# A graph network's closing stage: inverse root by Newton steps on VectorE, own rows from a contiguous second store, two groups a chunk weighted by ScalarE

## The chip, the cores and the metric

The program runs on one core of a Trainium2 chip. The metric is the device time of one execution in microseconds (us), lower is better. The core's engines are TensorE (PE in the rows), VectorE (DVE), ScalarE (ACT), GpSimd (POOL) and SyncE (SP, which here only issues DMAs and waits). Each runs its own program in order, and they meet at semaphores.

## The reference, cut to what matters

Three layers run one after the other on 128 samples of 128 tokens: a convolutional tokenizer, an attention block with an MLP, and a mixture of four experts whose gates come from a graph attention over 262,144 edges. All 16,384 (sample, token) pairs are nodes. Only the gates and the mixing are touched by the change:

```
# num, den, e_max: sums and the maximum over the edges that end at a node (from earlier stages)
e     = leaky_relu(a_src[src] + a_dst[dst])          # with a loop edge node -> node
alpha = exp(e - e_max[dst]) / (denom[dst] + 1e-16)
agg   = segment_sum(h[src] * alpha) + b_gat          # 16 numbers a node
mu    = agg.mean(-1);  var = ((agg - mu) ** 2).mean(-1)
scores = ((agg - mu) * rsqrt(var + 1e-5) * gamma + beta).reshape(M, 4, 4).mean(1)
top 2 of the 4 scores, w = softmax of these two
out   = h + sum over experts of w[expert] * expert_output[expert]   # 64 numbers a node
```

## The kernel before, in words

The program is a sequence of stages, each a block of per-engine programs, with a barrier of all engines between two blocks. The stages are: tokenizer and sort of the edges; attention (which also writes a table row for each node); graph (gathers rows for all edges, scans them, and runs the experts on TensorE); and the closing stage `mix_experts`. A sample is one column of the tiles and a token one of the 128 partitions.

**Where the table rows come from.** In the attention stage, `table_group` (`tabg`) holds, for a group of GB = 8 samples, 24 numbers a node: 20 for `node_src` (4 source scores, 16 features) and 4 for `node_dst` (destination scores). SP stores both (L765 to L768), in runs of 20 and of 4 numbers, for 16 groups. VectorE waits for these stores before it fills the same buffer again two groups later (L1281, in front of L1282). At the stage's end SP waits until every store has landed (L783).

**The closing stage** works in five chunks of 24, 32, 32, 24 and 16 samples (`CUTS`), which are called chunk 0 to chunk 4 here. They hold 3, 4, 4, 3 and 2 groups of 8 samples. For each chunk:

- POOL fetches one row of 24 numbers for every node, by one indirect DMA a sample (L2153, 128 of them in all), from `edge_state` into `segment_rows`. These are the sums over a node's edges.
- SP loads own rows, own destination scores and three small vectors at the very start (L1982 to L1985), and for each chunk the tokens and the expert outputs (L1989, L1990), the latter two a chunk after the other's fetches have landed.
- DVE computes the gates (`gates`): L2040 to L2044 need the own rows, L2046 needs the chunk's fetched rows, and so on to the variance (L2082). The inverse root is one `pow` on POOL (L2161), which stands in POOL's order between fetches: after the first 14 fetches of the next chunk (`MEANWHILE`). DVE goes on at L2086 and ends the gates with L2117; L2124 tells ACT that they are ready.
- DVE mixes the experts group by group (`mix`): multiply by the gates (L2022), add the experts in two steps (L2024, L2026), add to the tokens (L2028). For the chunk's last group ACT does the multiplication, in 32 instructions (L2140), and DVE does the three additions of that group (a "weighted" mix) only in the next chunk, between the variance and the wait for the `pow`.
- SP stores each finished group (L1993).

Both sides of this order are written out by hand; nothing schedules it.

Of the kernel before, what the change touches and what calls it, by code (L numbers as in the profile page):

```python
# [20 lines left out]
LAT = 64  # L21
# [582 lines left out]
def attention(nc, d, planes, ordered, srci, ranks):  # L604
# [4 lines left out]
    with ctx:  # L609
# [120 lines left out]
        def _(sp):  # L730
# [23 lines left out]
            def step(s, par, a, b, c):  # L754
# [4 lines left out]
                if c:  # L759
# [6 lines left out]
                    for name, cut in (("node_src", slice(0, 20)), ("node_dst", slice(20, 24))):  # L766
                        sp.dma_start(d[name].rearrange("(b t) c -> t b c", t=128)[:, bass.ds(g * GB, GB), :], tabg[par][:, :, cut])\
                          .then_inc(S(f"table_out{par}"), 16)  # L768

# [12 lines left out]
            for par in range(2):  # L782
                sp.wait_ge(S(f"table_out{par}"), 32 * (G // 2))  # L783
                sp.wait_ge(S(f"h_out{par}"), 16 * (G // 2))
# [368 lines left out]
        def _(dve):  # L1153
# [50 lines left out]
            def step(s, par, a, b_, c):  # L1204
# [74 lines left out]
                if c:  # L1279
                    dve.wait_ge(S("table_ps"), C + 1)  # L1280
                    after(dve, S(f"table_out{par}"), 16 * (C - par))  # L1281
# [674 lines left out]
def mix_experts(nc, d, end_i, count):  # L1956
# [4 lines left out]
    with ctx:  # L1961
# [7 lines left out]
        own = n.sb("own_row", [128, B, CH])  # L1969
        dst = n.sb("own_dst_scores", [128, B, HEADS])  # L1970
# [5 lines left out]
        con = n.sb("minus_half_each", [128, 1, B])  # L1976
        block = ctx.enter_context(nc.Block())
        by_head = lambda a: a.rearrange("p b (h e) -> p b h e", e=EXPERTS)

        @block.sync  # L1980
        def _(sp):
            sp.dma_start(own[:, :, :], d["node_src"].rearrange("(b t) c -> t b c", t=128)).then_inc(S("rows_in"), 16)  # L1982
            sp.dma_start(dst[:, :, :], d["node_dst"].rearrange("(b t) c -> t b c", t=128)).then_inc(S("rows_in"), 16)
# [15 lines left out]
        def last_group(b):  # L1999

            return b.stop // GB - 1

        @block.vector
        def _(dve):
# [7 lines left out]
            def ready():  # L2012

                dve.wait_ge(S("node"), count_ops[0])

# [14 lines left out]
            def gates(q, b):  # L2030
# [10 lines left out]
                dve.wait_ge(S("rows_in"), 16 * 5)  # L2041
# [40 lines left out]
                v.tensor_scalar(var, var, 1.0 / 16, EPS, ALU.mult, ALU.add).then_inc(S("variance"), 1)  # L2082
                if q:
                    mix(last_group(chunks[q - 1]), weighted=True)
                dve.wait_ge(S("rstd"), q + 1)
# [33 lines left out]
            for q, b in enumerate(chunks):  # L2119
                gates(q, b)  # L2120
# [4 lines left out]
                for g in range(b.start // GB, last_group(b)):  # L2125
                    mix(g)
            mix(last_group(chunks[-1]), weighted=True)

        @block.scalar
        def _(act):  # L2130
            for q, b in enumerate(chunks):
# [6 lines left out]
                for sample in range(last_group(b) * GB, b.stop):  # L2138
                    for ex in range(EXPERTS):
                        m = act.activation(y[:, sample, ex, :], y[:, sample, ex, :], ACT.Identity, scale=top[:, sample, ex:ex + 1])  # L2140
                m.then_inc(S(f"mixed{last_group(b)}"), 1)

        @block.gpsimd
        def _(pool):
            pool.memset(con[:, 0, :], -0.5).then_inc(S("pow_constant"), 1)
            pool.wait_ge(S("pow_constant"), 1)

            MEANWHILE = 14

            def fetch(q, first, last=B):  # L2150

                for b in range(chunks[q].start, chunks[q].stop)[first:last]:
                    pool.indirect_dma_start(seg[:, b, :], None, d["edge_state"], bass.IndirectOffsetOnAxis(ap=end_i[:, b:b + 1], axis=0))\  # L2153
                        .then_inc(S(f"ends{q}"), 16)

            fetch(0, 0)
            for q, b in enumerate(chunks):
                if q + 1 < len(chunks):
                    fetch(q + 1, 0, MEANWHILE)
                pool.wait_ge(S("variance"), q + 1)  # L2160
                nc.gpsimd.tensor_tensor(one[:, 3, b], one[:, 2, b], con[:, 0, b], ALU.pow).then_inc(S("rstd"), 1)  # L2161
                if q + 1 < len(chunks):
                    fetch(q + 1, MEANWHILE)

# [82 lines left out]
```

## Time and profile before

| | us |
|---|---|
| median of 3 timed runs (lowest, highest) | 3803.49 (3803.45, 3811.44) |
| the profiled execution's own time | 3808.4 |
| its span in the profile | 3806.5 |
| DVE busy over the span | 2559.7 (67%) |
| POOL busy over the span | 2655.9 (70%) |
| PE busy over the span | 3064.5 (81%) |
| closing stage, first fetch to last DVE instruction | 3563.21 to 3803.51 |

The busy shares are averages over stages with different limits. In the closing stage PE does nothing at all, so the 81% say nothing about it. The stage's own rows, further down, show what ends last. Matmul ends are modelled, and POOL's durations are rough.

### The profile page before, as it was taken

What the parts mean: (1) busy time and instruction counts of PE and PEld (TensorE: products, weight loads), DVE (VectorE), ACT (ScalarE), POOL (GpSimd) and SP (SyncE); (2) the same over time, 40 slices, a digit from 0 to 9 for tenths busy, and PEclk for the clock granted to TensorE, in tenths of its full rate; (3) what the DMA queues carried; (4) which work ended last, traced back from release to release, by engine and by line L of the source; (5) the groups of instructions that cost most, each with busy time, mean ns of one, the idle gap of its engine ahead of it and who ended that gap; (6) DMA issues with size and microseconds to landing.
All of it is one profiled execution on the core that took longest, in us unless ns stands there. A gap on an engine that the chain in (4) does not pass through costs nothing. (4 is left out here: it accounts for less than half of the span.)

```text
span 3806.5 us, 43902 instructions
## 1 busy us (share of the span) xinstructions
PE 3064.5 (81%) x13746; PEld 2372.4 (62%) x13746; DVE 2559.7 (67%) x5178; ACT 1925.2 (51%) x5472; POOL 2655.9 (70%) x2356
## 2 busy tenths in 40 slices
PE   5899989898755777886699999999999999998000
PEld 4677767676544545654577777777777777777000
DVE  5798686767743555554456777787777777777367
ACT  3666666566413444544355555555555555554012
POOL 3577777777437765776677777777777777777474
PEclk9999999899856888887899999999999999999555
DMA  2000000011121211210222333323333233331633
GB/s 95 9 23 20 22 27 15 21 32 29 39 85 39 40 39 33 34 26 17 76 55 53 83 84 80 84 69 80 76 84 83 66 83 85 84 82 36 147 105 75
DMA packets 176063, 220.37 MB, mean 58 GB/s; under 512 B 112467, under 2 KB 142610, under 8 KB 167922
## 3 DMA queue, kind: packets, MB, share of 16 engines
q10 hardware_dynamic: 23184, 121.65, 9.1%
q1 hardware_dynamic: 99106, 76.64, 7.4%
q0 software_dynamic: 53568, 19.73, 5.5%
q8 instruction: 82, 1.34, 0.1%
q14 instruction: 123, 1.01, 0.1%
HBM read 128.40 MB, written 71.06 MB: 52 GB/s over the span
## 5 line engine op out<-in xcount | busy, mean ns | idle before, releaser
L1526 POOL DMA_INDIRECT gathered<-scratch_node_src,gather_index x1280 | 1253.9, 980 | 404.9 <-issue 389.8
L1588 PE MATMUL rows_ps<-table_plane,window_hot 128*128 128x512 f32 x6144 | 1484.2, 400 | 29.8 <-ACT quarter_rows L1693 22.5
L1588 PEld LDWEIGHTS rows_ps<-table_plane,window_hot 128*128 128x128 f32 x6144 | 1151.1, 189 | 357.8 <-issue 62.8
L389 PE MATMUL conv_out<-conv_in,w_conv 128*128 128x512 f32 x3600 | 900.7, 413 | 152.9 <-DVE conv_in L194 98.7
L389 PEld LDWEIGHTS conv_out<-conv_in,w_conv 128*128 128x128 f32 x3600 | 703.2, 196 | 349.6 <-issue 127.0
L1640 ACT ACTIVATE near_squared<-source_rows,window_rows 128x256 f32<-128x256 f32 x768 | 348.4, 502 | 457.6 <-PE rows_ps L1588 455.7
L1774 DVE TENSOR_SCALAR window_hot<-source_rows,window_rows 128x256 fp32r<-128x256 f32 x768 | 250.8, 368 | 300.8 <-PE rows_ps L1588 298.7
L1789 DVE COPY_PREDICATED rows_ps<-window_bits,rows_ps 128x512 f32<-128x512 int32 (+1 forms) x768 | 427.6, 557 | 17.9 <-PE rows_ps L1588 4.7
L226 DVE TENSOR_TENSOR keys<-keys 128x1024 f32<-128x1024 f32 x232 | 335.5, 1487 | 40.4 <-DMA keys<-keys 37.5
L1643 ACT ACTIVATE window_hot<-near_squared,one_column 128x512 fp32r<-128x512 f32 x384 | 277.8, 723 | 12.5
L480 ACT ACTIVATE relu<-relu,stat 128x128 f32<-128x128 f32 (+1 forms) x384 | 158.5, 503 | 169.2 <-POOL stat L551 169.2
L1693 ACT ACTIVATE quarter_rows<-rows_ps 128x256 f32<-128x256 f32 x384 | 146.7, 382 | 157.2 <-DVE rows_ps L1789 147.1
L221 DVE TENSOR_TENSOR keys<-keys 128x512 f32<-128x512 f32 x220 | 189.5, 922 | 1.4
L562 POOL TENSOR_TENSOR relu<-relu,ln_gain 128x1024 f32<-128x1024 f32 (+1 forms) x48 | 144.9, 3020 | 65.2 <-ACT relu L480 64.6
L471 ACT ACTIVATE act_dump<-relu,stat 128x128 bf16<-128x128 f32 (+1 forms) x384 | 155.4, 408 | 48.2 <-POOL stat L539 48.2
L2153 POOL DMA_INDIRECT segment_rows<-scratch_edge_state,end_index x128 | 140.4, 1097 | 38.7 <-issue 38.2
L1074 POOL DMA_INDIRECT edge_blocks<-scratch_sorted_keys,block_of_node x128 | 130.6, 1021 | 44.1 <-issue 33.6
L549 POOL TENSOR_TENSOR stat<-stat,minus_half 128x8 f32<-128x8 f32 x64 | 136.3, 2130 | 5.0
L1871 DVE TENSOR_TENSOR_SCAN state<-rescale_and_weight,state,weighted 128x64 f32<-128x64 f32 x512 | 139.5, 356 | 0.1
L545 POOL TENSOR_TENSOR stat<-stat,inverse_width 128x8 f32<-128x8 f32 x64 | 37.3, 583 | 146.3 <-ACT act_dump L471 146.0
L1653 ACT ACTIVATE expert_hidden<-expert_hidden_ps,b_expert 128x512 f32<-128x512 f32 x128 | 81.0, 684 | 114.2 <-PE expert_hidden_ps L1567 114.1
L1804 DVE COPY_PREDICATED quarter_rows<-window_bits,quarter_rows 128x768 f32<-128x768 int32 (+2 forms) x192 | 129.1, 672 | 4.8 <-ACT quarter_rows L1693 0.4
(336 smaller groups left out, 4380.9 us busy)
## 6 DMA issues: line engine op xcount, KB each, us to landing
source_rows<-scratch_src_rows ACTq DMA_DIRECT2D x32, 1536.0 KB, 7.6
scratch_edge_state<-state ACTq DMA_DIRECT2D x32, 768.0 KB
gathered<-scratch_node_src,gather_index POOLq DMA_INDIRECT x1280
scratch_expert_out<-expert_out ACTq DMA_DIRECT2D x16, 1024.0 KB, 3.9
ring<-gathered SPq DMA_DIRECT2D x32, 400.0 KB, 2.9
x_raw<-in_x_dram ACTq DMA_DIRECT2D x16, 768.0 KB, 4.2
scratch_res<-normed ACTq DMA_DIRECT2D x16, 512.0 KB, 2.7
res_group<-scratch_res SPq DMA_DIRECT2D x16, 512.0 KB
```

Source lines behind the costliest of these rows:

```text
L221: did(nc.vector.tensor_tensor(b[:, up, h], a[:, up, 0], a[:, up, 1], ALU.min if up == h else ALU.max))
L226: did(nc.vector.tensor_tensor(b[:, h], a[:, 0], a[:, 1], ALU.max if h else ALU.min))
L389: m = nc.tensor.matmul(out[:, bank, :].rearrange("p (b j) -> p b j", j=J), wt(a), src[par][:, b, :, dd, kh:kh + J], start=(i == 0 and q == ...
L471: o = act.activation(dump[k][:, b, :], src[:, b, :], ACT.Square, bias=stat[k][:, 1, b:b + 1], accum_out=stat[k][:, 2, b:b + 1])
L480: o = act.activation(src[:, b, :], src[:, b, :], ACT.Identity, scale=stat[k][:, 4, b:b + 1], bias=stat[k][:, 5, b:b + 1])
L1526: pool.indirect_dma_start(stage[par][:, f, :], None, d["node_src"], off(ap=idx[par][:, f:f + 1], axis=0))\
L1588: m = mm(gps[b % 2][:, t, :], pick_hot[b % 2][:, k, 128 * t:128 * t + 128], planes[plane][:, k, :, :].rearrange("p h c -> p (h c)"), start ...
L1640: m = act.activation(near[b % 2][:, k, :], src_row[c % 2][:, 128 * BT * b:128 * BT * (b + 1)], ACT.Square, bias=lo_of[:, 1, 2 + k:3 + k])
L1643: act.activation(pick_hot[b % 2][:, 2:4, :], near[b % 2][:, :, :], ACT.Relu, scale=-1.0, bias=one_col[:, :]).then_inc(S("hot_near"), 1)
L1693: act.activation(quarter[:, BT * b:BT * (b + 1), :], gps[b % 2][:, :, 0:128], ACT.Copy).then_inc(S("quarter"), 1)
L1774: m = v.tensor_scalar(pick_hot[b % 2][:, k, :], row_of, lo_of[:, 0, k:k + 1], None, ALU.is_equal)
L1789: v.copy_predicated(rows[:, :, 0:w], mask, rows[:, :, w:2 * w]).then_inc(S("halved"), 1)
```

## The change

It does three things in the closing stage, the second of which also adds an instruction to the attention stage.

1. The inverse root moves from POOL to DVE. A new function `rsqrt` takes the variance's bits, shifts them by one, subtracts them from a constant and makes three Newton steps: 12 instructions on a tile of 128 x (samples of the chunk), each waiting for the one before. POOL's program is then the 128 fetches and nothing else.
2. SP stores each group's 24 numbers a second time, in the order of `table_group`, to a new array `node_rows`. The closing stage loads own rows and destination scores from it in one DMA. The waits for table stores count three DMAs for a group where they counted two.
3. ACT multiplies the last two groups of a chunk of three or four, and the last group of the chunk of two. Their additions on DVE now come before the next chunk's gates.

```diff
@@ attention stage, SP
                     for name, cut in (("node_src", slice(0, 20)), ("node_dst", slice(20, 24))):
                         sp.dma_start(d[name].rearrange("(b t) c -> t b c", t=128)[:, bass.ds(g * GB, GB), :], tabg[par][:, :, cut])\
                           .then_inc(S(f"table_out{par}"), 16)
+                    sp.dma_start(d["node_rows"][:, bass.ds(g * GB * 24, GB * 24)], tabg[par][:, :, :].rearrange("p b c -> p (b c)")).then_inc(S(f"table_out{par}"), 16)
@@ attention stage, DVE
-                    after(dve, S(f"table_out{par}"), 16 * (C - par))
+                    after(dve, S(f"table_out{par}"), 24 * (C - par))
@@ closing stage
-        own = n.sb("own_row", [128, B, CH])
-        dst = n.sb("own_dst_scores", [128, B, HEADS])
+        rows24 = n.sb("own_rows", [128, B, CH + HEADS])
+        own, dst = rows24[:, :, 0:CH], rows24[:, :, CH:]
+        by_act = [[g for g in range(b.start // GB, b.stop // GB)][-2 if b.stop - b.start > 2 * GB else -1:] for b in chunks]
-            sp.dma_start(own[:, :, :], d["node_src"].rearrange("(b t) c -> t b c", t=128)).then_inc(S("rows_in"), 16)
-            sp.dma_start(dst[:, :, :], d["node_dst"].rearrange("(b t) c -> t b c", t=128)).then_inc(S("rows_in"), 16)
+            sp.dma_start(rows24[:, :, :], d["node_rows"].rearrange("t (b c) -> t b c", c=CH + HEADS)).then_inc(S("rows_in"), 16)
@@ closing stage, DVE
+            def rsqrt(to, x, whole, part):
+                did(v.tensor_scalar(whole.bitcast(I32), x.bitcast(I32), 1, None, ALU.logical_shift_right))
+                ready()
+                did(v.tensor_copy(part, whole.bitcast(I32)))
+                ready()
+                did(v.tensor_scalar(to.bitcast(I32), part, -1.0, float(0x5F3759DF), ALU.mult, ALU.add))
+                ready()
+                for _ in range(3):
+                    did(v.tensor_tensor(part, to, to, ALU.mult))
+                    ready()
+                    did(v.scalar_tensor_tensor(part, part, -0.5, x, ALU.mult, ALU.mult))
+                    ready()
+                    did(v.scalar_tensor_tensor(to, part, 1.5, to, ALU.add, ALU.mult))
+                    ready()
-                v.tensor_scalar(var, var, 1.0 / 16, EPS, ALU.mult, ALU.add).then_inc(S("variance"), 1)
-                if q:
-                    mix(last_group(chunks[q - 1]), weighted=True)
-                dve.wait_ge(S("rstd"), q + 1)
+                did(v.tensor_scalar(var, var, 1.0 / 16, EPS, ALU.mult, ALU.add))
+                ready()
+                rsqrt(rstd, var, pen, mean)
             for q, b in enumerate(chunks):
+                if q:
+                    for g in by_act[q - 1]:
+                        mix(g, weighted=True)
                 gates(q, b)
...
-                for g in range(b.start // GB, last_group(b)):
+                for g in range(b.start // GB, by_act[q][0]):
                     mix(g)
-            mix(last_group(chunks[-1]), weighted=True)
+            for g in by_act[-1]:
+                mix(g, weighted=True)
@@ closing stage, ACT
-                for sample in range(last_group(b) * GB, b.stop):
-                    for ex in range(EXPERTS):
-                        m = act.activation(y[:, sample, ex, :], y[:, sample, ex, :], ACT.Identity, scale=top[:, sample, ex:ex + 1])
-                m.then_inc(S(f"mixed{last_group(b)}"), 1)
+                for g in by_act[q]:
+                    for sample in range(g * GB, (g + 1) * GB):
+                        for ex in range(EXPERTS):
+                            m = act.activation(y[:, sample, ex, :], y[:, sample, ex, :], ACT.Identity, scale=top[:, sample, ex:ex + 1])
+                    m.then_inc(S(f"mixed{g}"), 1)
@@ closing stage, POOL
-            fetch(0, 0)
-            for q, b in enumerate(chunks):
-                if q + 1 < len(chunks):
-                    fetch(q + 1, 0, MEANWHILE)
-                pool.wait_ge(S("variance"), q + 1)
-                nc.gpsimd.tensor_tensor(one[:, 3, b], one[:, 2, b], con[:, 0, b], ALU.pow).then_inc(S("rstd"), 1)
-                if q + 1 < len(chunks):
-                    fetch(q + 1, MEANWHILE)
+            for q, b in enumerate(chunks):
+                for k in range(b.start, b.stop):
+                    pool.indirect_dma_start(seg[:, k, :], None, d["edge_state"], bass.IndirectOffsetOnAxis(ap=end_i[:, k:k + 1], axis=0))\
+                        .then_inc(S(f"ends{q}"), 16)
```

The order of the instructions moves at two places. The first is POOL in the closing stage, whose program before was this (`segment_rows` are the fetches, `of_each_node` the `pow`):

```order
L2145 MEMSET minus_half_each 128x128
L2153 DMA segment_rows<-scratch_edge_state,end_index 128x24 x38
L2161 TENSOR_TENSOR of_each_node<-of_each_node,minus_half_each 128x24
L2153 DMA segment_rows<-scratch_edge_state,end_index 128x24 x32
L2161 TENSOR_TENSOR of_each_node<-of_each_node,minus_half_each 128x32
L2153 DMA segment_rows<-scratch_edge_state,end_index 128x24 x32
L2161 TENSOR_TENSOR of_each_node<-of_each_node,minus_half_each 128x32
L2153 DMA segment_rows<-scratch_edge_state,end_index 128x24 x24
L2161 TENSOR_TENSOR of_each_node<-of_each_node,minus_half_each 128x24
L2153 DMA segment_rows<-scratch_edge_state,end_index 128x24 x2
L2161 TENSOR_TENSOR of_each_node<-of_each_node,minus_half_each 128x16
```

After the change its whole program is `L2163 DMA segment_rows<-scratch_edge_state,end_index 128x24 x128`. The five `pow` and the memset are gone.

The second place is DVE where a chunk of 32 samples has its variance. Before, the three additions of the previous chunk's last group stand there, between the variance (L2082) and the first use of the inverse root (L2086):

```order
L2080 TENSOR_REDUCE of_each_node<-own_row 128x32
L2082 TENSOR_SCALAR of_each_node<-of_each_node 128x32
L2024 TENSOR_TENSOR expert_outputs<-expert_outputs 128x8x128
L2026 TENSOR_TENSOR expert_outputs<-expert_outputs 128x8x64
L2028 TENSOR_TENSOR tokens<-tokens,expert_outputs 128x512
L2086 TENSOR_TENSOR segment_rows<-segment_rows,of_each_node 128x32x16
```

And now, in the changed file's lines (L2094 is the variance, L2014 to L2025 the new function, whose last three rows stand three times, L2097 the first use):

```order
L2094 TENSOR_SCALAR of_each_node<-of_each_node 128x32
L2014 TENSOR_SCALAR of_each_node<-of_each_node 128x32
L2016 CAST of_each_node<-of_each_node 128x32
L2018 TENSOR_SCALAR of_each_node<-of_each_node 128x32
L2021 TENSOR_TENSOR of_each_node<-of_each_node 128x32
L2023 SCALAR_TENSOR_TENSOR of_each_node<-of_each_node 128x32
L2025 SCALAR_TENSOR_TENSOR of_each_node<-of_each_node 128x32
```

The additions of the previous chunk have moved ahead of the gates: after the gates and two full mixes of a chunk of four groups there now come two weighted mixes (L2036, L2038, L2040) in a row, and only then the next chunk's first row (L2052):

```order
L2040 TENSOR_TENSOR tokens<-tokens,expert_outputs 128x512
L2036 TENSOR_TENSOR expert_outputs<-expert_outputs 128x8x128
L2038 TENSOR_TENSOR expert_outputs<-expert_outputs 128x8x64
L2040 TENSOR_TENSOR tokens<-tokens,expert_outputs 128x512
L2036 TENSOR_TENSOR expert_outputs<-expert_outputs 128x8x128
L2038 TENSOR_TENSOR expert_outputs<-expert_outputs 128x8x64
L2040 TENSOR_TENSOR tokens<-tokens,expert_outputs 128x512
L2052 TENSOR_SCALAR of_each_node<-edge_count 128x24
```

## Rows read from the trace of the kernel before

**Rows 1.** Chain of waits, its last part: start us, us, what

```profile
3711.83 5.46 POOL of_each_node L2161
...
3761.24 21.73 issue
```

**Rows 2.** Waits of DVE over the whole span: total us, times, longest us

```profile
DVE segment_rows L2086 <- POOL of_each_node L2161: 33.4, 5, 10.1
DVE loop_score L2042 <- DMA gain_shift_bias<-in_score_bias_dram: 28.1, 1, 28.1
```

**Rows 3.** Windows, POOL alone: us, busy (instructions), clock, DMA share, GB/s

```profile
3563.21:3592.89 29.68, 22.67 (x24) 0.50 1.29 102
3593.19:3610.80 17.61, 13.64 (x14) 0.50 0.93 374
3615.22:3659.54 44.32, 34.88 (x32) 0.50 0.37 128
3665.21:3711.81 46.60, 37.14 (x32) 0.50 0.29 93
```

**Rows 4.** Timeline of POOL, closing stage: start, us, engine, line, operation [idle before]

```profile
3591.95 0.94 POOL L2153 DMA_INDIRECT segment_rows<-scratch_edge_state,end_index  x1 [0.30 <-issue]
...
3623.17 2.36 POOL L2153 DMA_INDIRECT segment_rows<-scratch_edge_state,end_index  x1 [0.30 <-issue]
...
3692.07 0.95 POOL L2153 DMA_INDIRECT segment_rows<-scratch_edge_state,end_index  x1 [0.30 <-issue]
```

**Rows 5.** Timeline of DVE, closing stage, from chunk 0 on

```profile
3601.00 0.26 DVE L2046 TENSOR_TENSOR edge_and_loop_weight<-segment_rows,of_each_node 128x96 f32<-128x96 f32 x1 [9.59 <-DMA segment_rows<-scratch_edge_state,end_index]
...
3694.46 0.29 DVE L2046 TENSOR_TENSOR edge_and_loop_weight<-segment_rows,of_each_node 128x128 f32<-128x128 f32 x1 [5.42 <-DMA segment_rows<-scratch_edge_state,end_index]
...
3704.54 1.22 DVE L2024 TENSOR_TENSOR expert_outputs<-expert_outputs 128x1024 f32<-128x1024 f32 x1
...
3717.32 0.69 DVE L2086 TENSOR_TENSOR segment_rows<-segment_rows,of_each_node 128x512 f32<-128x512 f32 x1 [10.11 <-POOL of_each_node L2161]
...
3725.85 2.29 DVE L2022 TENSOR_TENSOR expert_outputs<-expert_outputs,max_score 128x2048 f32<-128x2048 f32 x1
...
3730.77 2.29 DVE L2022 TENSOR_TENSOR expert_outputs<-expert_outputs,max_score 128x2048 f32<-128x2048 f32 x1
...
3749.54 1.22 DVE L2024 TENSOR_TENSOR expert_outputs<-expert_outputs 128x1024 f32<-128x1024 f32 x1
...
3758.54 0.56 DVE L2086 TENSOR_TENSOR segment_rows<-segment_rows,of_each_node 128x384 f32<-128x384 f32 x1 [6.33 <-POOL of_each_node L2161]
...
3782.84 1.22 DVE L2024 TENSOR_TENSOR expert_outputs<-expert_outputs 128x1024 f32<-128x1024 f32 x1
...
3786.89 0.42 DVE L2086 TENSOR_TENSOR segment_rows<-segment_rows,of_each_node 128x256 f32<-128x256 f32 x1 [1.38 <-POOL of_each_node L2161]
...
3800.83 1.23 DVE L2024 TENSOR_TENSOR expert_outputs<-expert_outputs 128x1024 f32<-128x1024 f32 x1 [2.91 <-ACT expert_outputs L2140]
...
3802.82 0.69 DVE L2028 TENSOR_TENSOR tokens<-tokens,expert_outputs 128x512 f32<-128x512 f32 x1
```

**Rows 6.** Groups by form, closing stage: busy us, mean ns | idle before

```profile
L2102 DVE TENSOR_TENSOR own_row<-loop_score 128x32 f32<-128x32 f32 x32 | 4.2, 222 | 0.1
L2044 DVE SCALAR_TENSOR_TENSOR loop_score<-loop_score 128x128 f32<-128x128 f32 x2 | 0.6, 292 | 0.1
L2074 DVE TENSOR_SCALAR of_each_node<-of_each_node 128x32 f32<-128x32 f32 x2 | 0.4, 181 | 0.1
```

**Rows 7.** Timeline of ACT, closing stage, chunk 2

```profile
3725.98 7.75 ACT L2140 ACTIVATE expert_outputs<-expert_outputs,max_score 128x64 f32<-128x64 f32 x32 [1.61 <-DVE of_each_node L2124]
```

**Rows 8.** Timeline of SP, start of the closing stage

```profile
3563.40 11.73 SPq L1983 DMA_DIRECT2D own_dst_scores<-scratch_node_dst  x1
```

**Rows 9.** SP's own waits over the whole span

```profile
SPq L762 <- DVE h_new L1260: 357.7, 14, 30.9
SPq L783 <- DMA scratch_node_dst<-table_group: 3.8, 1, 3.8
```

More of the change, by code:

```diff
@@ L782, in _ @@
             for par in range(2):
-                sp.wait_ge(S(f"table_out{par}"), 32 * (G // 2))
+                sp.wait_ge(S(f"table_out{par}"), 48 * (G // 2))
                 sp.wait_ge(S(f"h_out{par}"), 16 * (G // 2))
@@ L1975, in mix_experts @@
         one = n.sb("of_each_node", [128, 4, B])
-        con = n.sb("minus_half_each", [128, 1, B])
         block = ctx.enter_context(nc.Block())
+        by_act = [[g for g in range(b.start // GB, b.stop // GB)][-2 if b.stop - b.start > 2 * GB else -1:] for b in chunks]
         by_head = lambda a: a.rearrange("p b (h e) -> p b h e", e=EXPERTS)
@@ L1997, in group @@
             return slice(g * GB, (g + 1) * GB)
-        def last_group(b):
-            return b.stop // GB - 1
         @block.vector
@@ L2040, in gates @@
                 did(v.tensor_scalar(pen, count[:, b], 0.0, NEG, ALU.is_equal, ALU.mult))
-                dve.wait_ge(S("rows_in"), 16 * 5)
+                dve.wait_ge(S("rows_in"), 16 * 4)
                 did(v.tensor_tensor(loop[:, b, :], own[:, b, 0:4], dst[:, b, :], ALU.add))
@@ L2143, in _ @@
         @block.gpsimd
         def _(pool):
[L2145 to L2153, printed above, removed]
-                        .then_inc(S(f"ends{q}"), 16)
@@ L2166, in program @@
 def program(nc, d):
     for name, shape in (("res", (T, B, 2 * J)), ("h2", (128, B * LAT)), ("zT", (128, G * GB // 2 * 128)), ("node_src", (NODES, CH)), ("node_dst", (NODES, HEADS)),
-                        ("dst_at_start", (EDGES, HEADS)), ("edge_state", (EDGES, CH + HEADS)), ("expert_out", (128, B, EXPERTS * LAT)), ("src_rows", (EP, 128)), ("sorted_keys", (EDGES,))):
+                        ("dst_at_start", (EDGES, HEADS)), ("edge_state", (EDGES, CH + HEADS)), ("node_rows", (128, B * (CH + HEADS))), ("expert_out", (128, B, EXPERTS * LAT)), ("src_rows", (EP, 128)), ("sorted_keys", (EDGES,))):
```

## The prediction, as recorded before the changed kernel ran

> **What bounds the kernel now.** I read the chain of waits first. Its end says that the closing stage is two things in a row: POOL's fetches, with the `pow` between them, up to 3761, then a stretch that the chain calls "issue" for 21.73 us [rows 1]. That stretch is not idle: DVE works all through it, on chunk 3's second half, its mixes and chunk 4's first half. So the chain has followed POOL where DVE was the one that was late. I therefore read the waits of DVE next. It waits 33.4 us for the `pow`, in five waits, and 28.1 us once for the own rows and vectors [rows 2]. Third, POOL by windows and by timeline: how fast do the fetches go, and what stops them [rows 3, 4]. Last, DVE's timeline, which gives the length of each piece of a chunk [rows 5].
>
> POOL: the first 24 fetches, with DVE idle beside them, take 29.68 us, so one starts every 1.25 us. Fetches 25 to 38 take 17.61 us where 13 x 1.25 + 0.94 = 17.19 were due, 0.4 us over. Fetches 39 to 70 take 44.32 us and 71 to 102 take 46.60 us, where 31 x 1.25 + 0.94 = 39.7 were due: 4.6 and 6.9 us over [rows 3]. The excess stands where DVE works: one fetch took 2.36 us beside a multiplication of a mix [rows 4]. Between the windows POOL stands still for fetching: 3615.22 - 3610.80 = 4.4 us and 3665.21 - 3659.54 = 5.7 us, each 0.3 more than the usual gap, so 4.1 and 5.4 us for a `pow` [rows 3].
>
> **Part 1, the inverse root moves.** Two terms.
>
> Term A, the fetches come earlier. Chunk 2 is the one from which DVE never catches up again, as shown below, so I follow its last fetch, number 88. It starts at 3692.07, and DVE begins the chunk at 3694.46, 2.4 us later [rows 4, 5]. From 3563.21 to 3692.07 are 128.9 us: 87 x 1.25 = 108.8, two `pow` 9.5, and 10.6 us lost beside DVE. After the change the two `pow` go, and the memset in front of the first fetch too (it starts at about 3562.6, -0.6). Of the 10.6 us I keep 9.1: before, five full mixes stand ahead of fetch 88, now three full ones and four weighted ones, and the two multiplications that are gone cost fetches up to 2.36 - 0.94 = 1.4 us each; the new small instructions give some back. Fetch 88 starts at 3562.6 + 108.8 + 9.1 = 3680.5, DVE begins chunk 2 at 3682.9, which is 11.6 us earlier.
>
> Is DVE free by then? A chunk of 32 takes it 3704.54 - 3694.46 = 10.1 us to the variance, the root, 3725.85 - 3717.32 = 8.5 us to the gates' end [rows 5], and the mixes of part 3: 10.1 + 2.7 + 8.5 + 18.3 = 39.6 us. Chunk 1's last fetch is number 56: 3562.6 + 55 x 1.25 + about 3.2 lost = 3634.6, so DVE starts it at 3637.0 and is done at 3677.1 with the half microsecond of the next chunk's first rows. 5.8 us are to spare. Behind 3682.9, chunk 2 ends at 3722.5, and chunk 3's last fetch (number 112, 24 x 1.25 and about 4 us later, about 3715) is long in. From there the path is DVE and ACT alone.
>
> Term B, behind the start of chunk 2. Between variance and first use of the root stand now 3717.32 - 3704.54 = 12.8, 3758.54 - 3749.54 = 9.0 and 3786.89 - 3782.84 = 4.05 us in chunks 2, 3 and 4, 25.8 us together [rows 5]. These hold the weighted mixes, which move, and the waits for the `pow` of 10.11, 6.33 and 1.38 us. They become the twelve-step root. The trace has no such chain. Its nearest rows: a one-input instruction on 128 x 32 takes 0.18 us, a two-input one 0.22, one of the kind that the Newton steps use 0.29 on 128 x 128 [rows 6]. From below 12 x 0.18 = 2.2 us, from above 12 x (0.29 + 0.04 for the gap) = 4.0. I take the small tiles: 3 x 0.21 + 9 x 0.23 = 2.7 us. Three chunks: 8.1 in place of 25.8, so -17.7 us.
>
> **Part 3, ACT weights two groups, and the additions come first.** A full mix takes 3730.77 - 3725.85 = 4.9 us, and a weighted one 3803.51 - 3800.83 = 2.7 (3803.51 is 3802.82 + 0.69) [rows 5]. ACT starts 0.1 us behind DVE's first multiplication and takes 7.75 us for a group [rows 7], so 15.5 for two. In chunk 2 DVE had three full mixes, 14.8 us, then went on. Now it has two, then waits for ACT's first group (ready at 7.9, no wait), then for its second at 15.6: 15.6 + 2.7 = 18.3 us, 3.5 more. In chunk 3 DVE had two full mixes, 9.8 us. Now it has one, waits from 4.9 to 7.9, adds, waits to 15.6, adds: 18.3, which is 8.5 more. In chunk 4, 4.9 + 2.91 wait + 2.7 is as before. Together +12.0: this part spends what part 1 gives, since DVE has nothing else in its order while ACT works. In chunks 0 and 1 the same wait lies in front of POOL's fetches and costs nothing.
>
> **Part 2, the second store.** Own rows and destination scores come now in runs of 20 and of 4 numbers; SP alone is held 11.73 us by the second of the two DMAs [rows 8], and DVE waits 28.1 us for them [rows 2]. But DVE needs chunk 0's fetched rows in any case, and their last fetch starts at 3591.95; DVE got on at 3601.00, 9.0 us later, where 2.4 us are normal [rows 4, 5]. So the late loads cost DVE some 7 us at the start. That is no term of the sum: chunk 0's DVE work of less than 39.6 us and then chunk 1's fit ahead of chunk 2 even if chunk 0 still began at 3601 (3601 + 39.6 + 39.6 = 3680.2, under 3682.9). It is cover for the sum, worth 0.
>
> Its price is in the attention stage. SP waits 357.7 us in 14 waits, 25.5 us a group, for the next group's output [rows 9], so an added issue of 0.4 us a group is hidden. At the stage's end it isn't: SP waits 3.8 us for the last store there [rows 9], and the third one queues behind it. Between 0 and another 3.8 us; I take 0.5, since its 128 runs are few beside those ahead of it.
>
> **Weighed against the Trainium skill.** The rows show one fetch of 2.36 us beside a multiplication [rows 4], and 14 fetches, seven of them beside the gates' smaller instructions, that lose 0.4 us together [rows 3]. The Trainium skill, SBUF — State Buffer, section "SBUF: two separate sides", states that VectorE and GpSimd share a port pair under an exclusive lock, and that fetch descriptors can't be written while VectorE holds it. By it more DVE work beside the fetches would eat the gain, which is the second rival. The trace agrees for the long instructions alone.
>
> The row shows 28.1 us of waiting for short runs [rows 2]. The Trainium skill, DMA: Bandwidth & Descriptors, section "Specifications", puts the smallest transfer for full rate at 512 bytes, and the old runs are of 80 and 16 bytes. By it the first load gets faster, which is the third rival.
>
> **The sum.** Term A -11.6, term B -17.7, part 3 +12.0, part 2 +0.5: -16.8 us. The profiled execution took 3808.4 us with a span of 3806.5, and would become 3791.6. The timed runs' median, 3803.49, lies 4.9 us below the profiled execution; I take the change off the median: 3803.5 - 16.8 = 3786.7.
>
> **The rivals.** The forecast, a path of DVE and ACT behind chunk 2: 3786.7, own range 3782 to 3793, chance 0.70.
>
> Rival 1, DVE's compressed work shuts the fetches out. In a full mix of 4.9 us three fetches started instead of four, one each 1.64 us. If the 64 fetches behind the first 24 all went so, fetch 88 would start at 3592.6 + 64 x 1.64 = 3697.5, 17 us behind my value, and the time is 3803.8, no change. For it: the 6.9 us lost in a window. Against: small instructions cost little, and multiplications get fewer. Chance 0.12, mostly part of the way, 3793 to 3803.
>
> Rival 2, the early first load carries through. If chunk 0's 7.2 us reached the end: 3779.5. Against: POOL sets the start of chunks 1 and 2. Chance 0.08, since a fetch loss below mine gives the same time.
>
> Rival 3, the Newton chain costs more: 0.3 us more a step than the rows give, as a wait of DVE for another engine does, is 12 x 3 x 0.3 = 10.8 us, 3797.5. Against: between dependent instructions of DVE's own the gap is some 0.04 us (0.1 us idle before two of them, rounded) [rows 6]. Chance 0.07.
>
> Rival 4, slower. The third store holds up the attention stage: DVE refills the buffer only when three stores have landed. It is slower than before once this costs over 16.8 / 16 = 1.05 us a group; at the 3.8 us of the one exposed landing it is 61 us, 3848. For it: the wait stands in DVE's order in front of all later work. Against: two groups lie between store and refill, and DVE has no wait for these stores among its listed ones. Chance 0.03.
>
> That the change does not do what it says has no chance worth a number: POOL's order holds only fetches.
>
> **How the numbers follow.** The open costs, all low: fetches that lose only 0.4 us in 14, some 2.6 instead of 9.1 (-6.5), a root of 2.2 us (-1.5), no price for the store (-0.5), 3778. All high: 6.9 lost in each 32 of 64 (+4.7), a root of 4.0 (+3.9), the full landing (+3.3), 3798.6. Both don't meet at once; the range 3780 to 3797 takes in most of rival 1 and of rival 3. What can be told from no change is 0.2%, 7.6 us, so faster means below 3795.9: the forecast and rival 2 whole, half of rivals 1 and 3: 0.70 + 0.08 + 0.06 + 0.04 = 0.88. Within 0.2% the other halves, 0.09. Slower 0.03.
>
> **What would show it.** POOL's 128 fetches without a gap over 3 us, their last start before 3745; chunk 2's L2058 (L2046 before) near 3683; twelve small DVE instructions in 2.7 us a chunk; in chunks 2 and 3 DVE waits for ACT, some 3 and 5 us, and from chunk 2 on it waits for no fetch; DVE's first wait ends near 3594. It is wrong if DVE waits for fetches in chunk 3 or 4 (rival 1), if a step of the root takes over 0.35 us (rival 3), or if the closing stage starts over 3 us later (rival 4).

## The result, and the profile after

The changed kernel takes 3790.3 us (median of 12 runs, 3779.5 to 3794.6), the kernel before 3805.4 us in the same series (12 runs, 3791.5 to 3814.5). The ratio is 0.9958, interval 0.9947 to 0.997, which is -16 us (-20 to -11). Forecast were -16.8 us and 3786.7.

The profiled execution of the changed kernel has a span of 3778.9 us, 27.6 less than the one before. Only 17.3 of these belong to the change. The closing stage, from POOL's first fetch to DVE's last instruction, is the measure for everything below, since it repeats to 0.3 us: 240.3 us before (3563.21 to 3803.51), and 223.0 us now (3552.91 to 3775.93). Of the rest, 10.1 lie in the attention stage (566.4 us before, 556.3 in this profile) and are chance, as a section below shows.

The waits in the changed kernel's last 240 us (who waited for whom, total, times, longest):

```profile
DVE edge_and_loop_weight L2058 <- DMA segment_rows<-scratch_edge_state,end_index: 32.8, 3, 22.0
DVE expert_outputs L2036 <- ACT expert_outputs L2156: 24.7, 7, 5.0
...
DVE loop_score L2054 <- DMA gain_shift_bias<-in_score_bias_dram: 9.0, 1, 9.0
```

The 33.4 us for the `pow` of [rows 2] are gone. In their place stand 24.7 us for ACT. The wait for the own rows fell from 28.1 to 9.0 us, but right behind it DVE now waits 22.0 us for chunk 0's fetched rows, where it waited 9.6 us before [rows 5].

The timeline of DVE in the changed kernel, with one row at the start of each piece from chunk 2 on (L2058 first use of fetched rows, L2014 first instruction of the root, L2097 its first use, L2034 first mix, L2052 next chunk), answers to [rows 5]:

```profile
3584.02 0.26 DVE L2058 TENSOR_TENSOR edge_and_loop_weight<-segment_rows,of_each_node 128x96 f32<-128x96 f32 x1 [22.05 <-DMA segment_rows<-scratch_edge_state,end_index]
...
3672.62 0.29 DVE L2058 TENSOR_TENSOR edge_and_loop_weight<-segment_rows,of_each_node 128x128 f32<-128x128 f32 x1 [5.42 <-DMA segment_rows<-scratch_edge_state,end_index]
...
3682.82 0.38 DVE L2014 TENSOR_SCALAR of_each_node<-of_each_node 128x32 int32<-128x32 int32 x1
...
3685.70 0.69 DVE L2097 TENSOR_TENSOR segment_rows<-segment_rows,of_each_node 128x512 f32<-128x512 f32 x1
...
3694.27 2.28 DVE L2034 TENSOR_TENSOR expert_outputs<-expert_outputs,max_score 128x2048 f32<-128x2048 f32 x1
...
3709.81 1.23 DVE L2036 TENSOR_TENSOR expert_outputs<-expert_outputs 128x1024 f32<-128x1024 f32 x1 [3.04 <-ACT expert_outputs L2156]
...
3712.41 0.17 DVE L2052 TENSOR_SCALAR of_each_node<-edge_count 128x24 f32<-128x24 f32 x1
...
3721.48 0.18 DVE L2014 TENSOR_SCALAR of_each_node<-of_each_node 128x24 int32<-128x24 int32 x1
...
3724.11 0.56 DVE L2097 TENSOR_TENSOR segment_rows<-segment_rows,of_each_node 128x384 f32<-128x384 f32 x1
...
3731.39 2.28 DVE L2034 TENSOR_TENSOR expert_outputs<-expert_outputs,max_score 128x2048 f32<-128x2048 f32 x1
...
3739.28 1.23 DVE L2036 TENSOR_TENSOR expert_outputs<-expert_outputs 128x1024 f32<-128x1024 f32 x1 [2.90 <-ACT expert_outputs L2156]
...
3746.92 1.23 DVE L2036 TENSOR_TENSOR expert_outputs<-expert_outputs 128x1024 f32<-128x1024 f32 x1 [4.95 <-ACT expert_outputs L2156]
...
3749.51 0.17 DVE L2052 TENSOR_SCALAR of_each_node<-edge_count 128x16 f32<-128x16 f32 x1
```

The root takes 3685.70 - 3682.82 = 2.9 us in chunk 2 and 2.6 in chunk 3. From L2034 to L2052 the mixes take 18.1 us in both. The last wait for fetched rows is the one in front of chunk 2. From there DVE waits for nothing but ACT, here and, for 0.5 us or less, within the gates.

The chain of waits of the changed kernel says the same in six rows (start, us, what):

```profile
3670.21 2.39 DMA segment_rows<-scratch_edge_state,end_index
...
3694.40 15.39 ACT expert_outputs L2156 x64
3709.81 1.24 DVE expert_outputs L2036
...
3731.51 15.38 ACT expert_outputs L2156 x64
3746.92 1.24 DVE expert_outputs L2036
...
3773.25 1.24 DVE expert_outputs L2036
```

Before, the chain followed POOL to its last fetch [rows 1]. Now it leaves POOL at fetch 88, and ACT's two 15.4 us stretches stand on it.

### The profile page after: what moved, and what is told of

Same layout as the page of the kernel before. It is cut to its first block and busy times, and to the rows that moved or that the text cites. A ratio compares the mean times of both kernels' runs of the same rounds, so it can differ in the third digit from the quotient of the medians.

```text
span 3778.9 us, 44094 instructions
## 1 busy us (share of the span) xinstructions
PE 3053.8 (81%) x13746; PEld 2368.3 (63%) x13746; DVE 2559.2 (68%) x5234; ACT 1956.8 (52%) x5600; POOL 2627.7 (70%) x2350
## 3 DMA queue, kind: packets, MB, share of 16 engines
q8 instruction: 83, 1.36, 0.2%
## 5 line engine op out<-in xcount | busy, mean ns | idle before, releaser
L1644 ACT ACTIVATE window_hot<-near_squared,one_column 128x512 fp32r<-128x512 f32 x384 | 277.6, 723 | 12.5
L2163 POOL DMA_INDIRECT segment_rows<-scratch_edge_state,end_index x128 | 136.4, 1066 | 45.9 <-issue 38.7
L1805 DVE COPY_PREDICATED quarter_rows<-window_bits,quarter_rows 128x768 f32<-128x768 int32 (+2 forms) x192 | 128.9, 671 | 4.8 <-ACT quarter_rows L1694 0.5
```

The costliest lines, as they stand in the source:

```text
L1644: act.activation(pick_hot[b % 2][:, 2:4, :], near[b % 2][:, :, :], ACT.Relu, scale=-1.0, bias=one_col[:, :]).then_inc(S("hot_near"), 1)
L2163: pool.indirect_dma_start(seg[:, k, :], None, d["edge_state"], bass.IndirectOffsetOnAxis(ap=end_i[:, k:k + 1], axis=0))\
```

## The experiments

All closing-stage lengths below are read as above. Chunk starts and fetches are given in us behind the first fetch. In the kernel before, chunk 2 starts at 131.25 and fetch 88 at 128.86; in the changed one, at 119.7 and 117.3. Eight of the eleven experiments were timed in one execution only, so their whole times decide nothing, and the stage's length is what is compared. The three timed more often are the changed kernel again, the cuts, and the cuts with the pieces.

### Part 1 taken back

```diff
-                rsqrt(rstd, var, pen, mean)
+                dve.wait_ge(S("rstd"), q + 1)      # and the five pow between POOL's fetches, as before
```

> The changed kernel with part 1 undone: the inverse root is again one pow on POOL between the fetches, the second store and ACT's two groups stay. I read the closing stage from POOL's first fetch to DVE's last instruction: 240.3 us in the kernel before, 223.0 in the changed one. My theory (part 1 gives the whole gain, part 3 costs): chunk 2 begins as late as before, its mixes take 3.5 us more, chunk 3's start moves and is partly absorbed by the wait for the pow, chunk 3's mixes take 8.5 us more: about 248.7 us, slower than before. Rival (a share of the gain comes from parts 2 and 3, by an earlier first load and four multiplications fewer on DVE): below 240 us, about 230.

Closing stage 243.8 us: 3.5 more than before and 20.8 more than the changed kernel. So parts 2 and 3 without part 1 are a loss, as my theory has it and the rival doesn't. My number was 4.9 us too high. DVE still waits 43.5 us for the `pow`:

```profile
DVE segment_rows L2097 <- POOL of_each_node L2177: 43.5, 5, 12.2
```

That is 10 us more than the 33.4 of [rows 2], since the additions that filled part of the gap stand elsewhere. What I had missed: fetch 88 comes at 126.6 instead of 128.9, since the fetches ahead of it lose 2.2 us less beside DVE. Whether the two multiplications fewer or the earlier loads bring that, this run doesn't tell. It explains 2.2 of the 4.9 us; the rest is open.

### Part 1 alone

```diff
 (the kernel before, with rsqrt on DVE behind the weighted mix, and POOL's program 128 fetches)
-                dve.wait_ge(S("rstd"), q + 1)
+                ready()
+                rsqrt(rstd, var, pen, mean)
```

> The kernel before with part 1 alone: Newton steps on DVE, POOL only fetches, own rows by the two old loads, one group a chunk by ACT with its additions behind the next chunk's variance. My theory: 221.1 us for the closing stage, 1.9 less than the changed kernel (223.0), and the attention stage's end is as before. Rival (parts 2 and 3 carry a share): 229 us or more.

219.75 us, 1.4 less than my number. Part 1 alone gives 20.6 us, 3.3 more than all three parts together. So the gain is part 1's, and the other two take some of it back. Which of them does, the old loads below show: parts 1 and 3 without part 2 come to 224.7 us, so part 3 costs 5.0 us and part 2 gives 1.7 of them back.

### ACT weights one group

```diff
-        by_act = [...][-2 if b.stop - b.start > 2 * GB else -1:]
+        by_act = [...][-1:]
```

> The changed kernel with ACT multiplying one group a chunk, additions still ahead of the next gates. My theory (the wait for ACT's second group costs more than the multiplication it saves): chunk 2's mixes 17.4 instead of 18.3 us, chunk 3's 12.5 instead of 18.3, fetch 88 about 1.2 us later: closing stage 217.3 us. Rival (the second group on ACT pays): DVE has four more multiplications of 2.3 us, 223.0 + 9.1 = 232 us.

217.5 us, as forecast, 5.5 less than with two groups. DVE in chunk 3 now (timeline) does two full mixes and the weighted one without a wait:

```profile
3734.96 2.29 DVE L2034 TENSOR_TENSOR expert_outputs<-expert_outputs,max_score 128x2048 f32<-128x2048 f32 x1
...
3744.78 1.22 DVE L2036 TENSOR_TENSOR expert_outputs<-expert_outputs 128x1024 f32<-128x1024 f32 x1
3747.37 0.17 DVE L2052 TENSOR_SCALAR of_each_node<-edge_count 128x16 f32<-128x16 f32 x1
```

12.4 us from first mix to next chunk instead of 18.1.

### Six Newton steps

```diff
-                for _ in range(3):
+                for _ in range(6):
```

> The changed kernel with six Newton steps instead of three, which doubles the suspected cost of the root; nine more instructions of 0.22 us a chunk, 2.0 us. My theory (from chunk 2 on the path is DVE's, chunks 0 and 1 have some 5 us to spare): three chunks count, closing stage 223.0 + 6.1 = 229.1 us. Rival (DVE is the path throughout): five chunks, 233.2 us. Second rival (the steps lie beside a wait for fetches): 223 us.

229.3 us, 6.3 more. Chunk 2 starts 0.3 us later, and each of the chunks 2, 3 and 4 is some 2 us longer. Only three of the five chunks count, so from chunk 2 on DVE's own chain sets the end, and in chunks 0 and 1 the root is nearly free. One instruction of a step costs what small tiles cost, 0.19 us for 128x32 and 0.03 behind it (groups by form: busy, mean ns | idle before):

```profile
L2021 DVE TENSOR_TENSOR of_each_node<-of_each_node 128x32 f32<-128x32 f32 x12 | 2.3, 192 | 0.4
```

### The old loads

```diff
-                    sp.dma_start(d["node_rows"][...], tabg[par]...)
-            sp.dma_start(rows24[:, :, :], d["node_rows"]...)
+            sp.dma_start(own[:, :, :], d["node_src"]...)
+            sp.dma_start(dst[:, :, :], d["node_dst"]...)
```

> The changed kernel with part 2 undone: no second store, own rows and destination scores by the two old loads. Chunk 0's first use of fetched rows was 31.1 us behind the first fetch with the new load and 38.0 us with the old ones (newton alone). My theory (POOL sets the start of chunk 2, so the late start is taken up): chunk 0 starts at 38, chunk 1 about 1 us later than 73.8, chunk 2 again at 119.7, closing stage 223.0 us as in the changed kernel; from the last table copy to the first gather 11.3 us instead of 11.8. Rival (the early load carries through): all later starts and the end move by 6.9 us, 229.9 us.

224.7 us, 1.7 more: neither number. Chunk 0 starts at 38.4 instead of 31.1, chunk 1 at 75.6 (+1.8), chunk 2 at 121.4 (+1.7), and the end keeps that. Of 7.3 us at the start 5.6 are taken up and 1.7 are not. At chunk 1 it was DVE that came late: it waited for no rows there, where it had waited 5.3 us. At chunk 2 it was not DVE, as it still waited 5.22 us for the rows:

```profile
3674.79 0.29 DVE L2058 TENSOR_TENSOR edge_and_loop_weight<-segment_rows,of_each_node 128x128 f32<-128x128 f32 x1 [5.22 <-DMA segment_rows<-scratch_edge_state,end_index]
```

It was POOL: fetch 88 started at 119.1 instead of 117.3. The same DVE work beside the fetches costs them more or less, by where it meets them; the experiment with pieces, below, shows how. From the last table copy to the first gather, 10.8 us instead of 11.8, so the second store takes back 1.0 us of these 1.7. This stretch isn't as steady as the closing stage: the three profiles without the second store have 10.8 to 11.3 us, the eight with one of it 11.5 to 12.5, some 0.9 us more in the mean.

### Three stores, and eight

```diff
-                    sp.dma_start(d["node_rows"][...], tabg[par]...).then_inc(S(f"table_out{par}"), 16)
+                    for name in ("node_rows", "node_rows_b", "node_rows_c"):      # eight names in the other run
+                        sp.dma_start(d[name][...], tabg[par]...).then_inc(S(f"table_out{par}"), 16)
```

> The changed kernel with two more copies of the contiguous store for each of the 16 groups, into arrays of their own, all of them waited for: the suspected cost of part 2 three times. My theory (only the exposed end of the attention stage pays): from the last table copy to the first gather 11.8 + 2 x 0.54 = 12.9 us, attention stage from first to last table copy between 556 and 567 us as in all runs so far, closing stage 223.0. Rival (the stores hold the attention stage up in each group, over 1.05 us a store): 2 x 16 x 1.05 = 34 us more in the attention stage, about 597 us.

Closing stage 223.15, table copy to gather 12.8, both as forecast. But the attention stage, from first to last table copy, took 573.2 us, outside the 556 to 567 that I had named, though far from 597. That left the question whether a store costs 0.2 us in each group, so it was asked again with eight. (The pieces, below, have 570.0 us with one second store, so such a length doesn't need three.)

> The changed kernel with eight contiguous stores a group instead of one, seven of them into arrays that nothing reads. With no, one and three such stores the last four groups of the attention stage took 37.6 us each whenever the granted clock there was 0.81. Theory (the stores lie beside 25 us in which SP waits, and the stage's length goes by the granted clock): groups of 37.6 us or less again, attention stage at most 575 us; from the last table copy to the first gather 11.8 + 7 x 0.5 = 15.3 us; closing stage 223.1. Rival (stores cost the stage in every group, as 573.2 us with three of them may say: 0.2 us a store and group): 566 + 7 x 3.4 = 590 us, groups of 39 us.

The attention stage took 566.45 us, as in the kernel before (566.43). The exposed end is 13.3 us, less than the 15.3 that I had; seven more stores cost 1.5 us there. The same two groups of the stage in windows (us, PE busy, PEld, DVE, ACT, POOL, granted clock, DMA share, GB/s), first with eight stores:

```profile
1666.65:1704.24 37.59, 31.02 (x162) 21.60 (x161) 20.22 (x43) 18.34 (x44) 27.56 (x25) 0.82 0.22 39
1704.24:1741.82 37.58, 31.02 (x161) 21.65 (x160) 20.18 (x43) 18.34 (x44) 27.54 (x25) 0.82 0.21 38
```

and with no second store at all (part 1 alone):

```profile
1664.89:1702.47 37.58, 31.02 (x162) 21.76 (x161) 20.12 (x42) 18.35 (x44) 27.56 (x25) 0.82 0.08 18
1702.47:1740.04 37.57, 31.01 (x161) 21.73 (x159) 20.09 (x42) 18.35 (x44) 27.55 (x24) 0.82 0.08 17
```

The DMA share goes from 0.08 to 0.22 and the group takes the same 37.58 us. Seven more stores hold up neither the group nor the stage, so the fourth rival falls. The granted clock of 0.82 is a mean: in the first window of the run without the store it stands at 1.00 (2.4 GHz) for some stretches and at 0.50 (1.2 GHz) for others.

### The changed kernel again

> The changed kernel itself once more, with a second profile beside the others on one chip. My theory (the attention stage's 556.3 us in its first profile, against 566.4 before, is chance of that execution, since kernels with and without the second store showed 563.2, 566.5, 563.2 and 566.4): closing stage 223.0 us again, and an attention stage of 563 to 567 us with 7 chances in 10. Timed ratio to before 0.9956 from the closing stage alone (-17.3 + 0.5 us). Rival (the change shortens the attention stage by 10 us): 556 us again and a ratio of 0.993.

Closing stage 223.2 us, attention stage 566.6 us: the 556.3 us of the first profile were chance. The timed ratio is 0.9971 (0.9958 to 0.9984), -11 us (-16 to -6), against -16 us (-20 to -11) the first time. The closing stage and the stage's end give -16.8 us in both. That lies inside the first interval and 0.8 us outside the second, so of the two timings the first agrees with the trace and the second is lower than it. The two intervals overlap between -16 and -11 us, and no profile shows a cost that would take the difference; it stays open.

What does vary is seen in the attention stage's group before the last ones. In the first profile of the changed kernel:

```profile
1663.20:1699.30 36.10, 29.16 (x162) 21.88 (x161) 20.55 (x44) 18.35 (x44) 29.02 (x26) 0.86 0.10 21
1699.30:1733.70 34.40, 29.36 (x156) 20.80 (x155) 19.23 (x42) 18.35 (x44) 26.12 (x23) 0.85 0.10 22
```

With a granted clock of 0.86 and 0.85 in the mean, where the rows above have 0.82, the same matmuls keep PE busy 29.2 instead of 31.0 us and the group takes 36.1 or 34.4 us instead of 37.6. That the clock goes with the length is shown; what grants more of it in one execution than in another is not. Over 16 groups the stage came out between 556 and 573 us in 13 profiles, with and without the second store. That is as much as this change gives, and why the closing stage was read alone.

### Other cuts

```diff
-        CUTS = [0, 24, 56, 88, 112, B]
+        CUTS = [0, 24, 56, 80, 104, B]
-        by_act = [...][-2 if b.stop - b.start > 2 * GB else -1:]
+        by_act = [...][-1:]
```

> One group a chunk by ACT, and chunks of 24, 32, 24, 24, 24 samples instead of 24, 32, 32, 24, 16. My theory (with one group on ACT, DVE catches up with the fetches, so that the last fetch and one chunk's work behind it end the kernel): fetches end near 178 us, the last chunk is 12 + 2.7 us of gates plus 12.5 us of mixes behind that, closing stage 210.6 us, 12.4 less than the changed kernel, timed ratio to the kernel before about 0.9925. Rival (DVE is the limit whatever the cuts): as one group with the old cuts, 217.5 us, ratio 0.994; a larger last chunk then costs, up to 223 us.

210.25 us, as forecast, and 7.3 less than one group by ACT with the old cuts. Timed it is 3775.8 us, ratio 0.993 (0.9913 to 0.9947). DVE waits for fetched rows in three chunks, the last one included (2.3 us), so POOL's last fetch and one chunk behind it set the end.

### Multiplications in four pieces

```diff
-                    v.tensor_tensor(y[:, b], y[:, b], top[:, b, :]..., ALU.mult).then_inc(done, 1)
+                    for k in range(4):
+                        two = slice(g * GB + 2 * k, g * GB + 2 * k + 2)
+                        i = v.tensor_tensor(y[:, two], y[:, two], top[:, two, :]..., ALU.mult)
```

> The changed kernel with each of DVE's multiplications of a mix (128x2048, 2.28 us) cut into four of 128x512. In the traces so far a fetch that starts inside such a multiplication ends 0.83 us after the multiplication's end, whenever it started: 2.36, 2.78 and 1.90 us long for starts 0.74, 0.32 and 1.2 us into it. Theory (the fetch is shut out until the instruction ends): with pieces of some 0.6 us three stretched fetches ahead of fetch 88 lose about 0.4 us each instead of 1.4, fetch 88 starts 3 us earlier, at 114.4 behind the first, chunk 2 too, and the closing stage is 220.1 us, since the slightly longer mixes lie beside ACT's groups. Rival (fetch and multiplication share bandwidth): the loss stays, 223.1 us.

219.3 us, 3.7 less than the changed kernel and 0.8 less than my number; chunk 2 starts at 116.0 instead of 119.7. The two timelines at the first mix, POOL's fetch beside DVE's multiplication. The changed kernel:

```profile
3602.07 0.94 POOL L2163 DMA_INDIRECT segment_rows<-scratch_edge_state,end_index  x1 [0.30 <-issue]
3603.32 2.36 POOL L2163 DMA_INDIRECT segment_rows<-scratch_edge_state,end_index  x1 [0.30 <-issue]
...
3602.57 2.28 DVE L2034 TENSOR_TENSOR expert_outputs<-expert_outputs,max_score 128x2048 f32<-128x2048 f32 x1
```

The second fetch starts 0.75 us into the multiplication, whose end is 3604.85, and ends at 3605.68, 0.83 us behind it. In pieces (four instructions in the row):

```profile
3613.83 2.49 DVE L2036 TENSOR_TENSOR expert_outputs<-expert_outputs,max_score 128x512 f32<-128x512 f32 x4
...
3614.57 1.36 POOL L2170 DMA_INDIRECT segment_rows<-scratch_edge_state,end_index  x1 [0.30 <-issue]
```

Same place, 1.36 us. All that the fetches ahead of number 88 lose beside DVE falls from 8.5 to 4.8 us, though the multiplications got longer by 0.2 us each. Sharing of bandwidth can't do that; being shut out until an instruction ends does.

It isn't only the multiplications that shut a fetch out, and not every instruction does. Two meetings at the same point, 0.36 us into an instruction of 0.69 us on 128x512 elements, from the changed kernel:

```profile
3641.58 1.15 POOL L2163 DMA_INDIRECT segment_rows<-scratch_edge_state,end_index  x1 [0.30 <-issue]
...
3641.22 0.69 DVE L2101 TENSOR_TENSOR segment_rows<-segment_rows,gain_shift_bias 128x512 f32<-128x512 f32 x1
...
3636.32 0.94 POOL L2163 DMA_INDIRECT segment_rows<-scratch_edge_state,end_index  x1 [0.31 <-issue]
...
3635.95 0.69 DVE L2092 TENSOR_REDUCE of_each_node<-own_rows 128x32 f32<-128x512 f32 x1
```

The instruction with two tensors as inputs holds the fetch, which ends 0.82 us behind it. The reduction, with one input, doesn't: the fetch takes its usual 0.94 us. And a fetch that has begun isn't stopped: the one at 3602.07, in the rows further up, took 0.94 us, though the multiplication began 0.50 us into it, and the multiplication took its usual 2.28 us.

The Trainium skill, SBUF — State Buffer, section "SBUF: two separate sides", states an exclusive lock on a port pair that VectorE and GpSimd share: whichever instruction starts first holds it for its whole length, and one of VectorE with two inputs in SBUF takes it only against a GpSimd operation that reads SBUF. The trace agrees on the two inputs and on the wait to the VectorE instruction's end. It differs on whoever starts first, since the multiplication that began during a fetch wasn't held up. No run here shows which part of a fetch needs the port; its row numbers come from `end_index` in SBUF.

Both together:

> The chunks of 24, 32, 24, 24, 24 with one group by ACT, and the multiplications in four pieces. Theory (shut out until the instruction ends): chunk 2 starts 2 us earlier, chunk 4 at 175.5 instead of 179.4, bound by DVE then, closing stage 207 us, timed ratio to before 0.9915. Rival (bandwidth is shared): more instructions and nothing gained, 211 us or more.

208.6 us, where 207 was forecast, timed 3773.6 us, ratio 0.9919 (0.9899 to 0.9939). This is the fastest version of the study by its median. Its interval overlaps that of the cuts alone; what tells the two apart is the closing stage, by 1.7 us. Chunk 4 starts at 177.2 instead of 179.4, right when DVE is ready: only two chunks still wait for fetches.

## Why the prediction was right, point by point

- **Term A**, chunk 2 starts 11.6 us earlier behind the stage's start. From DVE's first instruction in the stage: 131.9 us before, 120.3 now, -11.6. Two errors of 0.6 us cancelled in it, and that is luck. Removing the memset gave nothing: the first fetch still starts 0.6 us behind DVE's first instruction, as before. And the fetches ahead of number 88 lost 8.5 us beside DVE, not 9.1. The reason given for the 9.1, two multiplications fewer, isn't enough: with the new loads these fetches lose 9.5 us when ACT takes one group and 8.5 when it takes two, but with the old loads it is 9.8 and 10.4, the other way round. The spare time of DVE there was 5.4 us, of 5.8 worked out.
- **Term B**, 25.8 us of gaps become 8.1: they became 8.0 (2.9, 2.6 and 2.5). The price of the missing operation, bounded between 2.2 and 4.0 us by rows for other shapes, was right at the value of the nearest one. Terms A and B and part 3, as measured, come to 17.7 us, 0.4 more than the closing stage lost; that lies in the gates ahead of the root, 0.1 us longer in each of the three chunks.
- **Part 3**, +12.0: the mixes of chunks 2 and 3 take 18.1 us each where 14.7 and 9.8 stood, +11.7, and chunk 4 is as before. The size is right, but it is not what part 3 costs, as the word "spends" could be read: the additions had been hidden in the gap that part 1 closes. Its cost is the 5.0 us between part 1 alone and parts 1 and 3, or the 5.5 by which one group is faster.
- **Part 2**, 0 and +0.5: the second holds for this pair of profiles (11.3 us to 11.8 us; over all of them it is nearer 0.9), the first is not right. The step "that is no term of the sum" failed. Against the old loads the early first load gives 1.7 us. At chunk 2 DVE had the time to spare that I had worked out, but the fetches didn't come at the same time: where DVE's instructions meet them moved. That the first load became faster is plain (DVE's wait for it fell from 28.1 to 9.0 us), but length and number of its runs changed together, so the length alone isn't shown to be the cause.
- **The rule on the shared port.** I wrote that the trace agrees for the long instructions alone, and so kept a share of bandwidth open. That was a misreading. The 14 fetches that lost 0.4 us together [rows 3] mostly began beside no instruction with two tensors, or near the end of one: one fetch lost 0.30 us, another 0.09. The rows above show a gate instruction of 0.69 us holding a fetch like a multiplication does, and the pieces show that the time left of the instruction that a fetch meets is what counts.
- **The rivals.** 1 (fetches shut out) had one fetch each 1.64 us for 64 fetches in a row, which puts fetch 88 some 135 us behind the first; it came at 117.3. Its mechanism is real and is in the sum as the 9.1 us, its size was the pace inside a mix, taken for all DVE work. 2 (the start carries through) came out at a quarter. 3 fell at 0.22 us a step, 4 at eight stores. Where the prediction weighs the rules of the Trainium skill, it calls rivals 1 and 2 the second and the third.
- **What would show it** came out: the last fetch started at 3727.0, and chunk 2 has one wait for ACT, 3.04 us, chunk 3 two, 2.90 and 4.95 us, as the working of part 3 has them. One sign of being wrong was met to the letter: a step of the root over 0.35 us. Its first instruction took 0.38 us in chunk 2 and 0.37 in chunk 1, where it took 0.18 in chunk 3; why is open. The other eleven took 0.18 or 0.19, so rival 3 gains nothing from it.

## What to carry to other kernels

When a wait is removed, look at what had been hidden in it, and price the parts of a change separately: here part 1 gave 20.6 us, part 3 cost 5.0, and part 2 gave 1.7. Giving work to an idle engine pays only up to the moment at which the busy one would have to wait for it; in chunk 3, with one group, ACT was done 2 us before DVE needed it; with two, DVE waited 7.9 us for it. Where fetches issued by GpSimd are on the path, it can be worth cutting up long VectorE instructions beside them, even if VectorE itself gets slower; here it gave 3.7 us, and 1.7 with the better cuts.

## What the runs showed of the hardware

A GpSimd fetch that starts inside a VectorE multiplication of 2.28 us ends 0.83 us behind the multiplication's end, wherever between 0.3 and 1.2 us into it it began: durations of 2.78, 2.36 and 1.90 us for starts 0.32, 0.75 and 1.20 us into it, against 0.94 us alone. A VectorE instruction of 0.69 us with two tensors as inputs does the same, a reduction of the same length doesn't. A `pow` of 128x24 on GpSimd takes 4.2 us, of 128x32 5.5 us, as far as that engine's rough durations go; the twelve dependent VectorE instructions in its place take 2.6 and 2.9 us. And a change of 0.4% is seen best in the stage it touches: there the profiles repeat to 0.3 us, while whole executions of the changed kernel differ by 15 us. The profiles show differences of that size in the attention stage, whose groups are shorter where the mean granted clock is higher.
